# Four changes of order in a graph network kernel: root guess and corrections in the dense pass, loads of the sum pass, last norms of two attention passes

**Trace summary.** The page is one execution under the profiler, slowest core; times in us unless marked ns, Lnnn a source line. Parts: engine busy times, 40 slices in busy tenths (PEclk is TensorE's granted clock), DMA queues, the critical chain, the costliest instruction groups (busy, mean ns, idle before and its releaser), DMA issues. The chain is left out here.

```text
span 4617.4 us, 86358 instructions
## 1 busy us (share of the span) xinstructions
PE 4025.0 (87%) x18429; PEld 2735.0 (59%) x18429; DVE 3766.2 (82%) x12286; ACT 2678.6 (58%) x6395; POOL 2675.9 (58%) x3572
## 2 busy tenths in 40 slices
PE   6888888698888787777568997999989999999998
PEld 5777777576666565555235554666655555555554
DVE  6888888797666677788689996777768999999998
ACT  3777777797777655555335552000007777777776
POOL 6777777576444454443176654666645555555554
PEclk9999999898999999999579998999999999999999
DMA  6998555566999766666488885888865555555554
GB/s 147 198 193 189 193 196 197 162 206 192 281 284 286 221 173 183 183 180 181 125 216 253 251 221 177 245 240 238 240 206 149 161 161 161 159 162 163 162 160 122
DMA packets 739343, 902.23 MB, mean 195 GB/s; under 512 B 139399, under 2 KB 555142, under 8 KB 739052
## 3 DMA queue, kind: packets, MB, share of 16 engines
q1 hardware_dynamic: 612844, 661.10, 48.3%
q0 software_dynamic: 126208, 238.14, 20.0%
HBM read 633.79 MB, written 389.09 MB: 222 GB/s over the span
## 5 line engine op out<-in xcount | busy, mean ns | idle before, releaser
L2398 PE MATMUL o_pRZ<-whhT,o_x3T 128*128 128x512 f32 x1564 | 736.9, 593 | 0.0
L2363 ACT ACTIVATE o_xg<-gi_bias 128x1536 f32<-128x1536 f32 x196 | 287.6, 1468 | 627.3 <-PEq L190 627.3
L2315 POOL DMA_INDIRECT o_xg<-E,node_i x391 | 491.5, 1257 | 146.7 <-issue 107.9
L674 ACT ACTIVATE d_x<-d_v,d_nm,d_rs 128x256 f32<-128x256 f32 x782 | 405.0, 589 | 125.2 <-DVE d_nm L535 124.6
L755 PE MATMUL d_pH<-W1x,d_x1T 128*128 128x256 f32 x1564 | 404.1, 388 | 0.0
L2403 PE MATMUL o_pN<-whhT,o_x3T 128*128 128x256 f32 x1564 | 402.3, 380 | 0.0
L2398 PEld LDWEIGHTS o_pRZ<-whhT,o_x3T 128*128 128x128 f32 x1564 | 282.3, 191 | 197.8 <-issue 187.6
L2173 PE MATMUL gi_pRZ<-wihT,gi_aT 128*128 128x512 f32 x792 | 374.2, 595 | 0.0
L2403 PEld LDWEIGHTS o_pN<-whhT,o_x3T 128*128 128x128 f32 x1564 | 266.5, 190 | 149.8 <-issue 129.7
L1035 POOL DMA_INDIRECT sum_Xd<-in_x,dst_i x198 | 187.5, 947 | 233.9 <-DVE efeat L1131 157.9
L755 PEld LDWEIGHTS d_pH<-W1x,d_x1T 128*128 128x128 f32 x1564 | 275.3, 196 | 46.7 <-issue 2.2
(11 more groups left out here) (399 smaller groups left out, 11722.4 us busy)
## 6 DMA issues: line engine op xcount, KB each, us to landing
E<-gi_gi SPq DMA_DIRECT2D x198, 384.0 KB, 3.6
X<-d_x SPq DMA_DIRECT2D x195, 260.0 KB, 2.8
d_x<-in_x SPq DMA_DIRECT2D x195, 256.0 KB, 4.9
X<-d_x SPq DMA_DIRECT2D x195, 256.0 KB, 4.4
o_xg<-X SPq DMA_DIRECT2D x195, 256.0 KB, 4.8
out<-o_out SPq DMA_DIRECT2D x195, 256.0 KB, 2.9
X<-heads_x SPq DMA_DIRECT2D x198, 130.0 KB, 3.6
X<-att_x SPq DMA_DIRECT2D x198, 130.0 KB
```

The costliest lines, as they stand in the source:

```text
L674: last = nc.scalar.activation(place(into, i)[0:R, j, 0:D], place(frm, i)[0:R, j, :], ACT.Identity, bias=nm[s][0:R, k, n, j:j + 1], scale=r ...
L2315: nc.gpsimd.indirect_dma_start(out=xg[i.slot][0:R, j, :], out_offset=None, in_=rows4[:, :], in_offset=bass.IndirectOffsetOnAxis(ap=g["node ...
L2363: nc.scalar.activation(xg[i.slot][0:R, 0:G, D:4 * D], g["gi_bias"][0:R, :].unsqueeze(1).to_broadcast([R, G, 3 * D]), ACT.Copy)\
L2398: nc.tensor.matmul(pRZ[2 * s + j][0:R, :], lhs(i, j, k), g["whhT"][:, k, 0:2 * D], start=(k == 0), stop=(k == KC - 1))
```

**Timings so far.**

| | us |
|---|---|
| median of 3 executions | 4620.99 (4613.66 to 4622.43) |
| profiled execution | 4619.19, span 4617.4 |
| TensorE busy | 4025.0 (87%) |
| VectorE busy | 3766.2 (82%) |
| ScalarE busy | 2678.6 (58%) |
| GpSimd busy | 2675.9 (58%) |

**Task.**

```python
x = _layernorm(x + _L0_gnn_ref(x, ...))   # h = x @ W_eff.T; msg = w * h[src]; segment_sum(msg, dst) + b
x = _layernorm(x + _L1_gnn_ref(x, ...))   # 8 heads: softmax over edges of a node and its self loop, elu
x = _layernorm(x + _L2_gnn_ref(x, ...))   # 1 head: softmax over the edges of a node
x = _layernorm(x + _L3_gnn_ref(x, ...))   # segment_sum(x[src] + rel) into a GRU cell
```

**Modification.**

- In `dense`, VectorE's guess (gs) moves from the end of its turn to the place between v0 and v1. GpSimd makes its corrections in the turn in which it writes the variances, ahead of that turn's lookups, where before they stood one turn later. VectorE's shifts wait for b4 and no longer for c2; ScalarE waits for c2 itself ahead of copying the ratio.
- In `edge_sum`, the loads of message rows, destination columns and edge attributes are issued three turns earlier.
- In `edge_heads` and `edge_attention`, the last norm on ScalarE (x2, x3) and its stores are made one turn later, and both passes have one turn more at the end.

```diff
@@ dense, VectorE
                 if j := joint(now, 7):
-                    dve.wait_ge(*RO.at(j, "c2"))
+                    dve.wait_ge(*RO.at(j, "b4"))
...
                     nc.vector.tensor_tensor(part("v0", i), ...)
+                if j := joint(now, 5):
+                    s = j.slot % 2
+                    dve.wait_ge(*RO.at(j, "e2"))
+                    if old := j.back(2):
...
+                        dve.wait_ge(*(A.at(second, "rh") if second else A.at(first, "x1")))
+                    nc.vector.tensor_scalar(flat(rs[s][:, :, :, :]).bitcast(I32), flat(ve[s][:, :, :, :]).bitcast(I32),
+                                            -0.5, float(0x5f3759df), ALU.mult, ALU.add).then_inc(RV.sem, 1)
                 if i := now.back(11):
                     dve.wait_ge(*V.at(i, "u"))
...
                 if i := now.back(11):
                     moments(i, 1)
-                if j := joint(now, 5):
...
@@ dense, GpSimd
-                if j := joint(now, 6):
+                if j := joint(now, 5):
                     s = j.slot % 2
@@ dense, ScalarE
                     s, n = where(i, 1)
+                    act.wait_ge(*RO.at(root(i, 1), "c2"))
                     nc.scalar.activation(place("x3", i)[0:R, 0:G, D:ROW],
@@ edge_sum
-    RING = 8
+    RING, AHEAD = 8, 3
...
+                def load(i):
+                    if i.number % AB == 0:
...
+                    if old := i.back(RING):
+                        sp.wait_ge(*M.at(old, "ag"))
+                    sp.dma_start(m[i.slot][:, :], g["MSG"][i.number * P:(i.number + 1) * P, :])\
+                        .then_inc(m_in[i.slot], 16)
+                    a = g["dst_cols"][i.number:i.number + 1, :]
+                    sp.dma_start(dc[i.slot][:, :], a.to_broadcast([P, P])).then_inc(cols_in[i.slot], 16)
+
+                for n in range(AHEAD):
+                    load(Item(RING, NB, 0, n))
+
                 def turn(now):
-                    if i := now.back(0):
...
+                    if i := now.back(-AHEAD):
+                        load(i)
@@ edge_heads
-        turns = Turns(RING, NB, LAG + 7)
+        turns = Turns(RING, NB, LAG + 8)
-        A = Steps(sm("heads_act", c), f"cy:{LAG} ex:{LAG + 1} T:4 hx:6 x2:{LAG + 6}")
+        A = Steps(sm("heads_act", c), f"cy:{LAG} ex:{LAG + 1} T:4 hx:6 x2:{LAG + 7}")
-                    if i := now.back(LAG + 7):
+                    if i := now.back(LAG + 8):
                         sp.wait_ge(*A.at(i, "x2"))
-                    if i := now.back(LAG + 6):
+                    if i := now.back(LAG + 7):
                         s, pair, j = i.slot, i.number // 2 % 4, i.number % 2
                         act.wait_ge(*S.at(pair_of(i), "nm"))
@@ edge_attention
-        turns = Turns(RING, NB, LAG + 9)
+        turns = Turns(RING, NB, LAG + 10)
-        A = Steps(sm("att_act", c), f"cy:{LAG} AT:{LAG + 1} x3:{LAG + 8} rh:5")
+        A = Steps(sm("att_act", c), f"cy:{LAG} AT:{LAG + 1} x3:{LAG + 9} rh:5")
-                    if i := now.back(LAG + 9):
+                    if i := now.back(LAG + 10):
                         sp.wait_ge(*A.at(i, "x3"))
-                    if i := now.back(LAG + 8):
+                    if i := now.back(LAG + 9):
                         s, pair, j = i.slot, i.number // 2 % 4, i.number % 2
                         act.wait_ge(*S.at(pair_of(i), "nm"))
```

More of the change, by code:

```diff
@@ L551, in turn @@
                         .then_inc(V.sem, 1)
+                if j := joint(now, 5):
+                    s = j.slot % 2
+                    dve.wait_ge(*RO.at(j, "e2"))
+                    if old := j.back(2):
+                        first, second = Item(RING, PAIRS + 1, old.round, old.slot * B + 3), \
+                            Item(RING, PAIRS + 1, old.round, old.slot * B - 7)
+                        if first.fixed:
+                            first, second = last_of(old, 0), last_of(old, 1)
+                        dve.wait_ge(*(A.at(second, "rh") if second else A.at(first, "x1")))
+                    nc.vector.tensor_scalar(flat(rs[s][:, :, :, :]).bitcast(I32), flat(ve[s][:, :, :, :]).bitcast(I32),
+                                            -0.5, float(0x5f3759df), ALU.mult, ALU.add).then_inc(RV.sem, 1)
                 if i := now.back(11):
@@ L997, in _ @@
             def _(sp):
-                def turn(now):
-                    if i := now.back(0):
[L1000 to L1012, removed]
+                def load(i):
+                    if i.number % AB == 0:
+                        s = i.number // AB
+                        if old := i.back(2 * AB + 1):
+                            sp.wait_ge(*V.at(old, "ef"))
+                        sp.dma_start(attr[s % 3][:, :, :], g["attr"][:, i.number:i.number + AB, :])\
+                            .then_inc(attr_in[s % 3], 16)
+                    if old := i.back(RING):
[6 more added lines that the diff above has]
+                    load(Item(RING, NB, 0, n))
+                def turn(now):
+                    if i := now.back(-AHEAD):
+                        load(i)
                     if i := now.back(7):
```

**Forecast.** Four stages were taken as bound differently: dense by GpSimd, sum pass by DMA engines, heads by VectorE's carry wait, attention by busy VectorE. 4621 - 5 - 22 - 72 - 4 + 5 gave about 4523 us, range 4475 to 4580.

**Effect.**

| | before | after |
|---|---|---|
| median of 4 executions, us | 4617.94 (4613.66 to 4622.43) | 4537.88 (4533.82 to 4543.27) |
| span of the profiled execution, us | 4617.4 | 4532.0 |

The account below looks back on a forecast made before the run.

Parts of the forecast that it names:

- dense: Dense pass: GpSimd sets the pace, VectorE's 104.0 us wait moves to the guess; forecast -5 us.
- sum pass: Sum pass: earlier loads hide VectorE's 121.2 us wait; DMA engines go from 0.91 to about 0.96 busy, -22 us.
- heads: Pass over heads: a norm one turn later frees the carry; two thirds of VectorE's 115.5 us wait saved, -72 us.
- attention: Attention pass: same shape as the pass over heads, but VectorE is busy 187.91 of 200 us; -4 us.
- extra turns: Extra drain turns of the passes over heads and attention: under 6 us, entered in the sum as +5 us.

**Why the prediction was right on the whole and wrong in two of its terms.**

The time, 4537.9 us, lies in the range of 4475 to 4580 us and the direction is right. The gain was 80 us where about 98 were forecast, and the terms missed by more than their sum shows: errors of +44 (dense), +15 (sum pass), -33 (heads), -8 (attention) and -5 us (extra turns) partly cancel, so that the total came this near is in part luck.

**The main cause** is the pass over eight heads, forecast at -72 us, measured at -105. The step was: ScalarE's norm waits 222.6 us for shifts that VectorE makes last in the same turn, the copy of the carry (the running sum that the next block takes over) stands behind that norm, and VectorE waits 115.5 us for the carry, so a norm one turn later frees it. That held. With this edit alone the kernel took 4517.67 us where before took 4621.12. With the norm left in its turn, and the shifts made first in VectorE's turn, it took 4513.77: what counted was that the shifts are ready before ScalarE meets them. The size was off: I expected one third of the 115.5 us to come back as waits between VectorE and TensorE (two thirds of it are 77 us; the forecast took 72). Nothing came back there: VectorE's wait for the carry fell by 95 us, to 20.0, it rose from 160.52 to 189.00 busy of 200 us, and no row of its waits for TensorE in this pass adds up to more than 1.5 us, before or after. TensorE's own wait for VectorE's product fell too, from 152.6 to 71.8 us.

**The dense pass** was forecast at -5 us and cost 38.6. The step "GpSimd sets the pace, so VectorE's wait only moves to the guess" (VectorE's first value for the reciprocal roots, which GpSimd then corrects) held: the wait of 104.0 us before the shifts fell to 5.1, and one of 134.9 us before the guess came. The prediction gave GpSimd 11.2 us of waits for VectorE; that was one row of several, which add up to 24 us of 850, and the reading stands. The step that failed is that GpSimd would save, in gaps and delayed small operations, a little more than it loses by waiting for the guess; no row had stood behind that saving. The wait was near its estimate (19.0 us against 20, though 4.0 of it was there before). In place of the saving came a loss of 24 us. GpSimd's three variance operations and one correction became 33 us shorter, three other corrections became 47 us longer, as they now fell beside VectorE's wide elementwise operations, and the indirect transfers 11 us longer. With the corrections put back one turn later and the rest of the change kept, the kernel took 4507.7 us; with all of the dense edit taken back, 4501.57; with the whole change, 4537.88.

The timeline after shows how a small operation is held:

```profile
649.92 0.66 DVE L541 SCALAR_TENSOR_TENSOR d_u<-d_pH,d_x 128x512 f32<-128x512 f32 x1
...
650.05 0.23 POOL L649 TENSOR_TENSOR d_y<-d_rs 128x24 f32<-128x24 f32 x1
...
651.10 0.69 DVE L568 SCALAR_TENSOR_TENSOR d_v<-d_ex,d_u 128x512 f32<-128x512 f32 x1
651.33 0.55 POOL L655 TENSOR_TENSOR d_rs<-d_rs,d_y 128x24 f32<-128x24 f32 x1
...
651.96 0.20 POOL L660 TENSOR_TENSOR d_w<-d_ve,d_rs 128x8 f32<-128x8 f32 x1
```

L655, which takes 0.23 us alone, starts inside VectorE's operation and ends 0.09 us behind it. L649 ran at 0.23 us beside VectorE's operation u (649.92 to 650.58 us), which reads one of its inputs from PSUM. From 200 to 700 us of this trace it is so each time: all 86 small operations behind the variances that start beside one of the two wide operations (L549, L568) take 0.55 to 0.71 us and end 0.06 to 0.10 us behind it; the 56 that start beside u take 0.22 to 0.23, and the 198 beside the norm statistics 0.20 to 0.24. The Trainium skill, "SBUF — State Buffer", section "Who interferes with whom", says that a VectorE instruction with two SBUF inputs contends with a GpSimd instruction that reads SBUF, and one with at most one SBUF input outside the two-port modes does not. By that rule, the trace agrees in both: the held operations stood beside those that read two SBUF tensors, the free ones beside one that reads PSUM and SBUF, or beside the norm statistics, which read one tensor.

**The sum pass** was forecast at -22 us and gave -6.9 in the profiles. The step that loads ahead would hide VectorE's wait of 121.2 us for the columns held; the step that the DMA engines' share of 0.91 bounds the pass failed. What bounds it is the number of transfers that SyncE issues. With the loads of message rows cut to 16 rows of 128, almost a fifth less traffic, the pass kept 438.8 us of 442.3 at a share of 0.79. With twice the buffers for the projected rows it kept 441.1 us. With one load for the columns of two blocks, the same bytes and half an issue less per turn, it fell to 405.4 us and the kernel to 4499.51. SyncE issues its four transfers of a turn back to back before and after the change, one in 0.53 us; so loads issued earlier only put the stores later, and the wait went from the columns to the store. How much of the 6.9 us is real stays open: this pass took 447.6 and 453.2 us in two other kernels with its old code, 447.5 and 446.9 in two with the new. On spreading transfers over several issuing engines, the Trainium skill, "DMA: Bandwidth & Descriptors", section "Rules for kernel authors", says that it brings no bandwidth and "only saves sequencer issue time". Issue time is what was short here, at 0.43 to 0.51 us per transfer; no run here issued from a second engine.

**Attention** was forecast at -4 us and gave -12.5. The direction and the reason to expect little (VectorE busy 187.91 of 200 us) held; the term was sized too small. ScalarE's wait for the shifts fell here too. Before and after, from the views of that tile:

```profile
  DVE att_nm L1969: 80.1, 79
...
  DVE att_nm L1976: 11.9, 11
```

This pass was not tested alone. It took 541.1 to 543.4 us in the three kernels with its old code and 530.9 to 537.3 in the six with the new, in the median 541.4 and 532.4, so about 9 us belong to it, and some of the 12.5 may be spread. The extra turns at the end, forecast at +5 us, are inside these two passes and were not measured apart: the heads pass took 608.5 us with its later norm and the extra turn, and 606.2 us with the shifts moved instead and no extra turn.

**What to carry to other kernels.**

Ask of each cross-engine wait where the awaited work stands in its engine's turn, and what stands behind the waiter: a result made last in a turn and wanted in the same turn cost 105 us, and moving either side cured it. A count of transfers per turn times the issue time of one belongs beside the busy shares, since the profile's busy times leave SyncE out. An issuing engine that is late moves the wait to whichever transfer it reaches last. Before an order is changed on the engine that sets the pace, look at what the moved operations will run beside.

**What the runs showed of the hardware that was not expected.**

- SyncE needs 0.43 to 0.51 us for most of these transfers and about 0.05 us between two, whether the transfer carries 128 rows or 16 (0.46 and 0.45 us in the median of the message load): with 16 the pass kept its time.
- A DMA share of 0.91 at 285 GB/s was no limit: the same pass went to 0.98 and 314 GB/s as soon as there were fewer issues.
- An operation of 0.21 to 0.23 us on GpSimd took 0.55 to 0.71 us each time that it started beside one of VectorE's elementwise operations on two SBUF tensors of 512 columns, and ended just behind it; one group of these cost 16 us over the pass.
